# Moving one picked column between scores and weighting in a graph attention kernel

### What is the reference?

```python
def _gat(x, src, dst, ea, W, a_s, a_d, a_e, We, b):
    n = x.shape[0]
    h = (x @ W.T).reshape(n, H, C)                    # H = 4 heads, C = 16
    a_src = jnp.einsum('nhc,hc->nh', h, a_s)
    a_dst = jnp.einsum('nhc,hc->nh', h, a_d)
    ef = (ea @ We.T).reshape(-1, H, C)
    a_edge = jnp.einsum('ehc,hc->eh', ef, a_e)
    alpha = jax.nn.leaky_relu(a_src[src] + a_dst[dst] + a_edge, 0.2)
    amax = jax.ops.segment_max(alpha, dst, num_segments=n)
    ex = jnp.exp(alpha - amax[dst])
    den = jax.ops.segment_sum(ex, dst, num_segments=n)
    alpha = ex / den[dst]
    out = jax.ops.segment_sum(alpha[:, :, None] * h[src], dst, num_segments=n)
    return out.reshape(n, H * C) + b
```

### Which lines change?

In the attention stages `take_picked` of column 0 of the next group and `make_hot` of column 0 of the group thereafter are done after the scores and before the wait for the exponentials; the loop at the head of a group keeps columns 1 and 2. A prologue does both for the first group. The amount of work is the same.

```diff
             def body(q, g, i, ahead=2):
                 k, n = q % 2, 2 * i + q // 2
-                for c in range(PICKS):
+                for c in range(1, PICKS):
                     take_picked(q, g, c)
                     if ahead > 0:
                         make_hot(g + 1, c)
...
                 nc.vector.memset(by_pick, 1.0)
                 dve.drain()
+                if ahead > 0:
+                    take_picked((q + 1) % AHEAD, g + 1, 0)
+                if ahead > 1:
+                    make_hot(g + 2, 0)
                 dve.wait_ge(exps_ready, g + 1)
...
             lane_of(1)
+            take_picked(0, 0, 0)
+            make_hot(1, 0)
             with dve.Fori(0, QUADS - 1) as i:
```

### Where does the old version spend its time?

The page is one execution under the profiler, slowest core; times in us unless marked ns, Lnnn a source line. Parts: engine busy times, 40 slices in busy tenths (PEclk is TensorE's granted clock), DMA queues, the critical chain, the costliest instruction groups (busy, mean ns, idle before and its releaser), DMA issues. The chain is left out here.

```text
span 11623.7 us, 186352 instructions
## 1 busy us (share of the span) xinstructions
PE 8914.9 (77%) x44423; PEld 4972.2 (43%) x44423; DVE 6944.8 (60%) x7451; ACT 2550.1 (22%) x2471; POOL 8554.7 (74%) x8978
## 2 busy tenths in 40 slices
PE   3555556445454459999999999946999999999993
PEld 2434444333333334444444444423444444444441
DVE  5554555111111138777877877844778778778784
ACT  1222222222222112222222222211222222222221
POOL 6777777777777667777777777756777777777774
PEclk8666666555555559999999999976999999999996
DMA  5333333333333212222222222211222222222222
GB/s 140 81 81 78 81 81 79 83 78 81 81 78 84 54 39 69 66 69 69 69 69 66 69 69 69 69 50 36 69 69 69 69 66 69 69 69 69 66 69 64
DMA packets 567808, 828.12 MB, mean 71 GB/s; under 512 B 362345, under 2 KB 367052, under 8 KB 557930
## 3 DMA queue, kind: packets, MB, share of 16 engines
q0 software_dynamic: 287008, 311.19, 14.9%
q10 hardware_dynamic: 100796, 342.32, 7.7%
q1 hardware_dynamic: 179118, 167.17, 6.5%
HBM read 462.92 MB, written 361.81 MB: 71 GB/s over the span
## 5 line engine op out<-in xcount | busy, mean ns | idle before, releaser
L1484 POOL DMA_INDIRECT stream<-att_table,idx x4030 | 3815.4, 947 | 1229.7 <-issue 1229.7
L826 POOL DMA_INDIRECT work<-relu_table,idx x3094 | 2932.0, 948 | 952.0 <-issue 943.1
L871 PE MATMUL psum<-work,ident 128*128 128x512 f32 x1000 | 745.0, 900 | 1678.1 <-DMA work<-relu_table,idx 1389.0
L1006 DVE TENSOR_TENSOR_SCAN work<-work,psum 128x1664 f32<-128x1664 f32 x125 | 452.6, 3621 | 2603.6 <-ACT psum L906 2603.6
L1484 POOL DMA_INDIRECT work<-att_table,idx x1346 | 1274.8, 947 | 453.4 <-issue 410.0
L1502 PE MATMUL psum<-h_nodes,dst_hi 128*128 128x476 bf16 x6000 | 1309.8, 374 | 144.2 <-DVE dst_hi L1607 143.9
L1502 PE MATMUL psum<-h_nodes,dst_lo 128*128 128x476 bf16 x6000 | 1259.5, 364 | 0.0
L1502 PE MATMUL psum<-h_nodes,one_hot 128*128 128x476 bf16 x6000 | 1258.4, 364 | 0.0
L863 PE MATMUL psum<-w_edge,stream 65*128 65x64 f32 x6250 | 1075.3, 350 | 179.2 <-ACT psum L906 179.2
L863 PEld LDWEIGHTS psum<-w_edge,stream 65*128 65x128 f32 x6250 | 1035.8, 262 | 340.6 <-ACT psum L906 338.9
L871 PEld LDWEIGHTS psum<-work,ident 128*128 128x128 f32 x1000 | 295.7, 325 | 1954.3 <-DMA work<-relu_table,idx 1272.8
(11 more groups left out here) (270 smaller groups left out, 9540.1 us busy)
## 6 DMA issues: line engine op xcount, KB each, us to landing
edge_rows<-work ACTq DMA_DIRECT2D x250, 900.0 KB
stream<-att_table ACTq DMA_DIRECT2D x7936, 0.3 KB
work<-att_table SPq DMA_DIRECT2D x7936, 0.3 KB
stream<-in_edge_attr SPq DMA_DIRECT2D x125, 800.0 KB
edge_sums<-work ACTq DMA_DIRECT2D x125, 800.0 KB, 3.5
stream<-att_table,idx POOLq DMA_INDIRECT x4030
work<-relu_table SPq DMA_DIRECT2D x3968, 0.2 KB
work<-relu_table,idx POOLq DMA_INDIRECT x3094
```

Source lines behind the costliest of these rows:

```text
L826: pool.indirect_dma_start(rows_g[q][:, t, :], None, m.relu_table, bass.IndirectOffsetOnAxis(m.idx[:, q, t:t + 1], 0)).then_inc(gathered[q] ...
L871: last_one = nc.tensor.matmul(proj[:, (t - lo) * D:(end - lo) * D], m.ident[:, :], rows_g[q][:, t:end, :].rearrange("p g c -> p (g c)"), s ...
L1006: nc.vector.tensor_tensor_scan(sums[k].rearrange("p c g -> p (c g)"), keeps.rearrange("p c g -> p (c g)"), terms.rearrange("p c g -> p (c ...
L1484: pool.indirect_dma_start(rows_g[q][:, t, :], None, m.att_table, bass.IndirectOffsetOnAxis(m.idx[:, q, t:t + 1], 0)).then_inc(gathered[q], 16)
```

### How long did it take before?

| | |
|---|---|
| time, median of 3 runs | 11,616.46 us (11,612.68 to 11,619.75) |
| profiled execution, its own time | 11,625.47 us |
| its span | 11,623.7 us |
| busy in the span: TensorE, GpSimd, VectorE, ScalarE | 77%, 74%, 60%, 22% |
| GpSimd gathers of the attention stages (L1484) | 5,376, from 4,271.6 to 11,368.4 us |
| TensorE granted clock, span 4,800 to 5,200 us | 1.00 |

### What did the forecast say?

The prediction took a loop through VectorE, ScalarE and the hand-issued row loads to bound the attention stages, not an engine's total. +124 us from the third position, less some 8 us given back, gave 11,732 us, range 11,680 to 11,755 us.

### Did it help?

The edit cost 1.0% of the run time.

| | before | after |
|---|---|---|
| time, median | 11,619.0 us (11,612.7 to 11,620.1, 5 runs) | 11,732.3 us (11,731.5 to 11,737.4, 5 runs) |
| ratio to before, 95% interval | | 1.010 [1.0085, 1.0114] |
| span of the profiled execution | 11,623.7 us | 11,730.4 us |

The kernel became 113 us slower. VectorE, which does the moved step, was busy for 6,944.8 us before and 6,958.4 us after, 14 us more, so most of the loss is waiting. TensorE was busy for 8,914.9 and 8,957.0 us, for the same 44,423 matmuls. Its granted clock was 0.98 or more in every stretch of 400 us from 4,400 to 7,600 and from 8,200 to 11,400 us, before and after.

A forecast was written before the change was run, and what follows sets the result against it.

The forecast's parts named there:

- The scores of the third position stay where they are: Third group position, attention stages: scores wait for rows ScalarE issued until 7071.55, start at 7073.92 and cannot come earlier.
- The moved step of 3.75 us overruns the wait of 1.90 us by about 2.0 us: Third position, between scores and weighting: +2.0 us for each of 31 rounds in each of two layers, +124 us.
- The first, second and fourth position neither gain nor lose: Second and fourth follow ScalarE's row issue, nothing won; in the first, the 5.5 us ScalarE wait exceeds the step.
- The last round and a TensorE that no longer waits for a late matrix give back some 8 us: Last round, which issues fewer rows, and TensorE, freed from late-matrix waits: together some 8 us less time.
- The rival forecast: Third position's rows land earlier: about 1.9 us saved per round until GpSimd's gathers limit; near 11,585 us; faster: chance 0.06.

### Why was the prediction right?

It said 11,732 us, and 11,732.3 us were measured. Its mechanism held; that the number fits to 1 us is luck, since one term of its sum was too small by more than half and other differences made up for it.

**The main cause.** In one of four group positions, the third, the scores need 128 rows that ScalarE issues one by one, the last 12 of them after the prefix sum of the group before. The scores that need them start 13.6 us after the end of that prefix sum, both with the change and with the step put back in this position alone (13.59 and 13.74 us in the first layer), though VectorE is ready some 4 us earlier. The change took 3.75 us of VectorE's work from before the scores, where it ended only 0.2 us ahead of those rows, and put it behind the scores, where only 1.9 us of waiting for the exponentials were there to hide it. The position grew from 24.92 to 26.91 us in the first layer and from 24.87 to 26.96 us in the second; no other position changed by more than 0.06 us. With the step put back in this position alone the kernel took 11,614 us, as before the change (ratio to before 0.9996 [0.9986, 1.0006]). With the step moved in this position alone it took 11,758 us, all of the loss and 26 us more. With the last 12 rows left out the changed kernel took 11,568 us, while the kernel before with the same rows left out took 11,634 us.

**The scores of the third position stay where they are, as their rows keep their distance from the prefix sum.** Right. The idle time before them was only 0.23 us in the kernel before, which is easily passed over: it says that two chains arrive there nearly together, and that hurrying one of them gains nothing. After the change it was 3.81 us and the scores had not moved. The last of the 12 loads was issued by 7004.56 us and the scores started at 7006.73, 2.17 us later. The Trainium skill, page "DMA: Bandwidth & Descriptors", section "Anatomy of one DMA — SWDGE (gpsimd) path", gives a DMA about 2.0 us of fixed cost, most of it until the write is confirmed; these loads come from ScalarE's queue, and the trace agrees with the size, 2.17 us here.

**The moved step of 3.75 us overruns the wait of 1.90 us by about 2.0 us, in 31 rounds of each layer, 124 us.** Right in size: 1.99 and 2.09 us by the timelines. The working was looser than the number, as 3.75 less 1.90 is 1.85. From scores to weighting the position grew by 2.19 us in the first layer (3.96 to 6.15 us), because the step took 3.85 us there with 0.24 us of idle time ahead of it, and the scores started 0.19 us sooner after the weighting before. Over 62 rounds it would be 126 us, but the last round of each layer did not grow (25.3 to 25.4 us and 25.8 to 25.2 us).

**The first, second and fourth position neither gain nor lose.** Right. Each waits for ScalarE before its weighting, and ScalarE's time counts from the prefix sum: copies, store, row loads, exponentials. In the second position the row issue ended at 6984.11 us and the weighting came at 6986.11. The 3.75 us that VectorE saves ahead of the scores in these positions turn into nothing.

**The last round and a TensorE that no longer waits for a late matrix give back some 8 us.** This term was mis-sized: it measured about 20 us. The profiled span grew by 106.7 us, some 20 us less than 126. Of this, 6.8 us are an earlier first weighting (4343.3 to 4336.5 us). The rest is at the end of each layer: the three last distances between weightings, 25.3, 25.5 and 23.6 us before in the first layer, became 25.4, 21.2 and 22.4 us, and in the second layer 25.8, 25.7 and 23.7 us became 25.2, 20.2 and 22.5 us. Probably VectorE's shorter way to the scores counts at last, as ScalarE issues fewer rows there; no run tests it. Inside the rounds nothing came back by way of TensorE. What made up for the difference: a round cost slightly more than put, the two profiled executions differ by 106.7 us where the medians differ by 113 us, and the median of the kernel before, 11,616.5 us in the forecast, is 11,619.0 us with two more runs.

**The rival forecast: 11,585 us if the rows of the third position land earlier once VectorE asks earlier.** Its condition was false for the change as it is. With the condition made true, by leaving 12 rows out, 11,568 us were measured, and the limit named then, GpSimd's gathers, was the one that showed: the scores waited 48.7 us for gathers in 44 groups.

**What the busy shares would have said.** TensorE is the busiest engine of these stages (396.5 of 400 us from 4,800 to 5,200 us), and it had idle gaps for a matrix made late: 67.3 us in the first layer. The change cut them to 16.8 us, and brought 76.9 us of waits for the lane numbers (L1603). The Trainium skill, page "Perfetto Trace Analysis", section "Identifying the Most-Contended Engine", advises to optimize the engine with the highest occupancy first, and judges TensorE's headroom by other measures than its matmul busy share. In this trace TensorE's weight loads were busy for 193.0 of the same 400 us. None of these shares shows the loss, because the loop's length was set by ScalarE's issue of rows and their landing. The gaps do not show it either: with the step put back in the third position the waits for the lane numbers fell to 10.8 us and those for a late matrix were 60.5 us, nearly as before the change, while the time was that of before. In the third position of the changed kernel VectorE waited 3.81 us for rows and not for TensorE, so TensorE's new waits come with the longer round; that they are a consequence is read from the trace, no run changes them alone.

### What carries over to other kernels?

Before moving work into a wait, ask what pins the start of the stretch that it leaves and the one that it enters, for each unrolled position by itself: a step that leaves a stretch with a late input (even if the wait there reads 0.2 us) gains nothing there, and all that exceeds the wait in the new place is paid. Move it only in the positions where the waiting input comes late enough behind it, or take away the pin first; here the same move was worth 66 us less time once the last rows did not hold. An average of waits over all positions hides this, since 1.9 us and 5.7 us of idle time stand before the same line.

### What did the runs show of the hardware?

- Row loads that ScalarE issues one after another took 0.40 to 0.41 us each (12 in 4.84 us, 20 in 8.25 us). In the second position ScalarE did no other work in that time: its exponentials began at 6984.22 us, just behind the last of 20 loads, though the scores were ready at 6980.1.
- Leaving 12 of these loads out of a round did not make the kernel before faster; it took 15 us more. ScalarE needed 9.83 us instead of 9.47 us for 24 of the loads that were left in the first layer, and 8.20 instead of 7.90 us for 20 of them in the second, for a reason that the runs don't settle.
- GpSimd's gathers took 0.945 us each with 0.30 us between them: 86 in a round are about 107 us, so the kernel before, at 107.3 us a round, was close to this limit as well. In the first layer of the kernel before, GpSimd waited for nothing behind its first gather; in the changed kernel, at 109.3 us a round, it waited 26.4 us there for weightings that free the first position's buffer.
